# Expert tiles of a graph and mixture-of-experts layer: where the token rows are turned and when a result is scattered

### What does this kernel compute?

```python
# x: 2048 x 512; 64 experts, top 2; w1, w3: 512 x 256, w2: 256 x 512 for each expert
x = x + gnn(layernorm(x))                  # x @ W, messages of 32768 edges, segment sum, relu
xf = layernorm(x)
scores = sigmoid(xf @ gate_w.T)
top_scores, top_idx = top_k(scores, 2)     # then normalised, times 2.5
buf[e, pos] = xf[token]                    # the rows of each expert
h = silu(buf[e] @ w1[e]) * (buf[e] @ w3[e])
y = h @ w2[e]
routed[token] = sum over 2 of score * y[e, pos]
x = x + shared(xf) + routed
```

### What does the change do?

TensorE's `step` turns token rows of tile c+2 between `down` of tile c-1 and `h_transpose` of tile c, where before it turned those of tile c+1 ahead of `up`. ScalarE's and VectorE's copies of the turned rows move to follow, behind their part of the hidden rows. One more tile's rows are turned ahead of the first step, and the last two steps turn none. GpSimd scatters the result of tile t-5, where before it was t-4, behind the gather of tile t; the staging columns grow from 8 to 9.

```diff
--- before.py
+++ after.py
@@ -56,7 +56,7 @@
 FIXED_STEPS = EXPERTS // DEEP - 2
 CHOOSE_STEPS = 4
 PLACE_STEPS = 2
-Y_LAG = 4
+Y_LAG = 5
 
 
 class Steps:
@@ -165,7 +165,7 @@
         g_hi, g_lo = gw_hi, gw_lo
         ht_hi, ht_lo = gw_hi, gw_lo
 
-        stage = sb("stage", [P, 2 * DEEP], u32)
+        stage = sb("stage", [P, DEEP + Y_LAG], u32)
         node_iota = onehot[:].bitcast(fp32)
         node_iota_i = work[:, 1024:2048].bitcast(i32)
         bias_hi = sb("bias_hi", [1, D], f32r)
@@ -509,7 +509,7 @@
 
             def y_scatter_late(i, c):
 
-                s = c % 2
+                s = (PLAIN_TILES - Y_LAG + c) % 2
                 pool.wait_ge(ey_evac, DEEP * i + (PLAIN_TILES - Y_LAG + 3 + c))
                 pool.tensor_copy(stage[:, DEEP + c:DEEP + c + 1], rows_tab[:, bass.ds(DEEP * i + (PLAIN_TILES - Y_LAG + c), 1), 1]
                                  ).then_inc(ystaged, 1)
@@ -524,7 +524,7 @@
                     pool.wait_ge(tables, 2)
                 if t >= Y_LAG:
                     pool.wait_ge(ey_evac, t - Y_LAG + 3)
-                    y_scatter(t % 2, rows_tab[:, t - Y_LAG, 1:2])
+                    y_scatter((t - Y_LAG) % 2, rows_tab[:, t - Y_LAG, 1:2])
             pool.wait_ge(experts_known, 1)
             late = pool.value_load(groups[0:1, 1:2], min_val=1, max_val=(MAX_TILES - PLAIN_TILES) // DEEP)
             with pool.Fori(0, late) as i:
@@ -761,17 +761,18 @@
                 last.then_inc(ey_ready, 1)
 
             def step(b, c, x_ahead=True, before=True):
-                if x_ahead:
-                    x_transpose(b, c + 1)
                 up(b, c)
                 if before:
                     down(b, c - 1)
+                if x_ahead:
+                    x_transpose(b, c + 2)
                 h_transpose(b, c)
 
             boundary(TILES)
             boundary(TILES + 1)
             x_transpose(0, 0)
             boundary(TILES + 2)
+            x_transpose(0, 1)
             step(0, 0, before=False)
             pe.wait_ge(tile_c, 1)
             for j in range(2):
@@ -787,7 +788,7 @@
                     step(DEEP * g, c)
             rest = DEEP * middle
             step(rest, 1)
-            step(rest, 2)
+            step(rest, 2, x_ahead=False)
             step(rest, 3, x_ahead=False)
             down(rest, 3)
 
@@ -931,12 +932,12 @@
 
             def step(b, c, before=True, ahead=2):
 
-                if ahead >= 1:
-                    x_high(b, c + 1)
                 silu(b, c)
                 if ahead == 2:
                     split13(b, c + 2)
                 h_high(b, c)
+                if ahead == 2:
+                    x_high(b, c + 2)
                 if before:
                     store(b, c - 1)
                 if ahead >= 1:
@@ -952,6 +953,7 @@
             act.wait_ge(y_ready, TILES)
             split2(0, 0)
             split13(0, 1)
+            x_high(0, 1)
             step(0, 0, before=False)
             for c in range(1, DEEP + 1):
                 step(0, c)
@@ -1418,13 +1420,13 @@
                                 ).then_inc(eh_ready, 1)
 
             def step(b, c, ahead=2):
-                if ahead >= 1:
-                    x_low(b, c + 1)
                 split2(b, c)
                 gated(b, c)
                 if ahead == 2:
                     split13(b, c + 2)
                 h_low(b, c)
+                if ahead == 2:
+                    x_low(b, c + 2)
 
             boundary(TILES + 1)
             split13(0, 0)
@@ -1433,6 +1435,7 @@
             x_low(0, 0)
             split13(0, 1)
             boundary(TILES + 3)
+            x_low(0, 1)
             step(0, 0)
             spare_rows()
             with v.Fori(0, FIXED_STEPS) as g:
```

### Where does the old version spend its time?

The page is one execution under the profiler, slowest core; times in us unless marked ns, Lnnn a source line. Parts: engine busy times, 40 slices in busy tenths (PEclk is TensorE's granted clock), DMA queues, the critical chain, the costliest instruction groups (busy, mean ns, idle before and its releaser), DMA issues.

```text
span 1050.4 us, 18136 instructions
## 1 busy us (share of the span) xinstructions
PE 919.1 (88%) x3750; PEld 642.4 (61%) x3752; DVE 809.1 (77%) x1810; ACT 538.4 (51%) x936; POOL 641.8 (61%) x573
## 2 busy tenths in 40 slices
PE   5499999159999999999999996999999999999850
PEld 3366665025666666666666675777777777777630
DVE  7788889147877777777777856878888888888657
ACT  0287888032433333333333304777788777777630
POOL 3577777577776756666666762456655565555630
PEclk8799999688999999999999988999999999999985
DMA  9464111277776656565666362899999999987739
GB/s 351 113 169 121 31 31 32 74 200 214 206 207 184 196 145 178 171 174 175 174 178 175 102 251 86 298 318 321 336 336 339 327 339 348 319 328 243 274 115 391
DMA packets 86174, 225.11 MB, mean 214 GB/s; under 512 B 19743, under 2 KB 29983, under 8 KB 85634
## 3 DMA queue, kind: packets, MB, share of 16 engines
q1 hardware_dynamic: 45042, 131.62, 34.9%
q0 software_dynamic: 35328, 84.21, 27.4%
q10 hardware_dynamic: 5776, 8.98, 2.6%
HBM read 202.38 MB, written 39.12 MB: 230 GB/s over the span
## 4 chain that ended last, share of the span: by engine, by line
PE 50%; POOL 15%; DMA 12%; issue 8%; DVE 8%; ACT 5%; DVEq 0%; ACTq 0%; POOLq 0%; SPq 0%
PE psum L719 12%; POOL sort_dram L462 12%; DMA rows<-xn_dram,rec 8%; PE psum L296 8%; PE psum L298 8%; PE psum L297 7%; ACT sw_hi L900 4%; PE psum L715 4%; PE psum L716 3%; DVE sw_lo L1393 2%; POOL ys_dram L507 2%; PE psum L731 2%; POOL rows L483 1%; DVE acc L1459 1%; DVE acc L1454 1%
## 5 line engine op out<-in xcount | busy, mean ns | idle before, releaser
L483 POOL DMA_INDIRECT rows<-hw_dram,scan x256 | 261.8, 1023 | 128.8 <-issue 76.1
L867 ACT ACTIVATE gw_hi<-rows,scan x158 | 110.8, 720 | 265.5 <-PE psum L716 227.6
L296 PE MATMUL psum<-sw_hi,xt_hi 128*128 128x512 f32 x448 | 187.1, 418 | 3.8 <-DVE acc L1314 3.8
L298 PE MATMUL psum<-sw_lo,xt_hi 128*128 128x512 f32 x448 | 179.4, 400 | 0.0
L297 PE MATMUL psum<-sw_hi,xt_lo 128*128 128x512 f32 x448 | 179.2, 400 | 0.0
L719 PE MATMUL psum<-rows,row_w 128*128 x316 | 164.2, 602 | 0.0
L507 POOL DMA_INDIRECT ys_dram<-scratch,rec x56 | 84.5, 1509 | 129.9 <-ACT scratch L930 102.6
L462 POOL DMA_INDIRECT sort_dram<-rec,rows x112 | 125.6, 1121 | 56.5 <-issue 33.8
L1289 DVE SCALAR_TENSOR_TENSOR gw_lo<-rows,scan,gw_hi x158 | 118.3, 749 | 34.0 <-issue 17.3
L1393 DVE TENSOR_TENSOR sw_lo<-rows,sw_hi 128x2048 fp32r<-128x2048 f32 x48 | 110.1, 2293 | 38.4 <-ACT sw_hi L900 38.4
L715 PE MATMUL psum<-gw_hi,row_oh 128*128 x158 | 105.2, 666 | 11.9 <-DVE gw_lo L1289 11.9
(11 more groups left out here) (268 smaller groups left out, 1843.8 us busy)
## 6 DMA issues: line engine op xcount, KB each, us to landing
rows<-in_L_ffn_w_dram SPq DMA_DIRECT2D x144, 512.0 KB, 6.5
scan<-in_L_ffn_w_dram SPq DMA_DIRECT2D x48, 512.0 KB, 6.4
ys_dram<-zeros SPq DMA_DIRECT2D x4, 2048.0 KB, 11.0
rows<-ys_dram SPq DMA_DIRECT2D x12, 512.0 KB, 8.0
acc<-in_x_dram SPq DMA_DIRECT2D x1, 4096.0 KB, 13.6
hw_dram<-scratch ACTq DMA_DIRECT2D x16, 256.0 KB, 4.1
rows<-hw_dram,scan POOLq DMA_INDIRECT x256, 3.7
xn_dram<-scratch ACTq DMA_DIRECT2D x16, 256.0 KB
```

Of the source, the lines that this page charges most:

```text
L296: pe.matmul(o, a_hi, b_hi, start=first, stop=False)
L298: return pe.matmul(o, a_hi, b_lo, start=False, stop=last)
L483: pool.indirect_dma_start(ring[:, PAIR * j + r], None, hw_dram, bass.IndirectOffsetOnAxis(sdst[:, t:t + 1], 0)).then_inc(gathered[j], 16)
L867: nc.scalar.activation(g_hi[:, bass.ds(((q + b) % 2) * 2 + s, 1), :], ring[:, bass.ds((q % QUADS_RING) * QUAD + 2 * s, 1), :], ACT.Copy, s ...
```

### What were the times without the change?

| what | value |
|---|---|
| time, median of 3 runs | 1055.29 us (1052.83 to 1057.33) |
| profiled execution | 1052.15 us, span 1050.4 us |
| TensorE, matmuls (PE) busy | 919.1 us, 88% |
| VectorE (DVE) busy | 809.1 us, 77% |
| ScalarE (ACT) busy | 538.4 us, 51% |
| GpSimd (POOL) busy | 641.8 us, 61% |
| silu of the expert tiles (L923) | 64 in the span, 48 of them from 720 to 980 us |
| gather of token rows, issue to landing, 720 to 980 us | 6.9 us median |
| one split of w1 and w3: ScalarE (L900), VectorE (L1393) | 1898 ns, 2293 ns |

### Did it help?

Change in run time: -1.6%.

The kernel takes 1035.64 us (median of 4 runs, 1034.71 to 1038.36) against 1054.41 us before (1052.83 to 1057.33): a ratio of 0.9836, 95% interval 0.9808 to 0.9865, or 18.8 us less by the medians. The forecast was 1040 us, 1031 to 1051.

What follows compares the result with a forecast made beforehand. The prediction took a two-tile loop of engines to set the step, with DMA close behind; 0.47 plus 0.15 us per two steps made 19 us over some 62 tiles, cut to 15 for later landings: 1040 us, range 1031 to 1051.

Steps and rivals of the forecast that it cites:

- a loop of engines over two tiles: Expert stage: up, silu, ScalarE's and VectorE's weight splits, gate product, turn of hidden rows, then up two tiles on; sets the step.
- last stretch: TensorE from the turn of hidden rows to up of tile c+2; the 0.47 us turn of token rows lay in it.
- the waits for gathered rows: TensorE's waits before turning token rows, 7.3 us in 48 tiles; the change was to take them out.
- The lead: Time from a gather's issue until its rows are needed; forecast to grow from about 5 us to about 10.
- fuller DMA engines: Expert stage: DMA busy share would have to rise from 0.91 to 0.97, losing part of the 19 us to later landings.
- both terms: Per two steps: 0.47 us for the moved turn and 0.15 us of ended waits, together 0.3 us a tile.
- Strongest way to no gain: DMA engines already full at 0.91: weight loads and scatters land later, ScalarE waits, time stays about 1053 us; within 0.5%: 0.13.

### Why was the prediction right?

**Main cause.** The step was set by a loop of engines over two tiles, and the turn of token rows, 0.47 us on TensorE, lay in its last stretch, between the turn of hidden rows and the up product. The change moves it to where TensorE waited for the gate product anyway. The clearest numbers for this come from two kernels with half of the weight rows left out, in which the DMA engines are busy for only 0.60 to 0.63 and nothing waits for weights or token rows: the steps were 5.45 us with the old order and 5.22 us with the new one, 0.23 us a tile, half of 0.47 us, as a loop over two tiles gives. The two differ in the scatter's lag as well, but with no wait for token rows the lag has nothing left to give. With all weights, and the later scatter in both, the kernel with the old place of the turn took 1048.36 us and the one with the new place 1035.64 us: 12.7 us of the 18.8 us by the medians, about 10 us by the ratios. In the traces of these kernels the turn gave 6.3 us of the 12.0 us gained in tiles 4 to 56 and the later scatter 5.8; waits for weights took 5.1 us back. The copies of the turned rows on ScalarE and VectorE moved together with the turn; no run moved the turn without them.

**The scatter's lag.** The prediction said that the longer lag lets POOL gather a tile further ahead and so ends the waits for gathered rows, worth 0.15 us in two steps. With the scatter one tile later alone the time was 1048.36 us, 5.8 us less than the kernel before beside it (1054.14 us), and the steps went from 5.55 to 5.44 us; the waits for rows, 10.3 us before in tiles 4 to 56, were gone. That is 0.11 us a tile, half as much again as the 0.075 of the forecast. The lead grew as forecast: the rows were turned 7.3 us after the start of their gather before and 11.0 us after it with both parts (medians of tiles 4 to 56).

**What the prediction did not say: the two parts need each other.** The turn's new place with the old lag made the kernel slower than before, 1075.94 us. Rows landed 6.9 us after their gather began and were turned 7.0 us after it (medians); the turn waited 47.4 us for them in 52 tiles, and through the turn the store, the scatter and the next gather waited too. The forecast had the lag as a second gain; it is the condition of the first.

**The sum.** Forecast was 0.3 us a tile, 19 us over 62 tiles, less some 4 us that fuller DMA engines would take back: 15 us, or 0.24 us a tile. In the traces both terms have about their size. With half of the weight rows left out, the steps of the changed kernel were 5.55 - 5.22 = 0.33 us shorter than before. With all weights they were 5.32 us: ScalarE waits 8.9 us for weights, a load lands 11.6 us after its issue, where it took 6.3 us in the kernel before (medians, 700 to 940 us), and tiles 4 to 56 take 5.1 us longer than with half of the rows. That leaves 0.23 us a tile, 12.0 us in these 52 steps. The DMA engines' share rose from 0.92 to 0.95 in them, not to 0.97.

The whole time fell by more, 18.8 us by the medians and 17.0 us between the two traced executions, and the forecast has no term for the rest. Of the 17.0 us, 6.3 lie ahead of tile 4, where the code is the same and the granted clock differed (0.86 before, 0.90 after, from 200 to 300 us): in the traced pair that part is luck. For the other executions the split is not known. The kernel with half of the weight rows took 1035.79 us, no less than the kernel with all of them, though it did not wait for weights; what its expert stage gained in the trace was lost ahead of it (tile 4 came at 678.95 us, not 669.76). Whether the other executions of the kernel after wait for weights as the traced one did stays open.

**Step lengths.** The forecast read 5.42 us before and 5.1 us after; the silu rows give 5.55 and 5.32. The first was 260 us divided by 48 silus, but only 47 of them start from 720 to 980 us (the 48th comes by 990): from 721.83 to 975.63 us they make 46 steps of 5.52 us. The second carries this on, since 5.52 less 0.31 is 5.21; 5.22 us was measured where no load was late, and waits for weights make up the other 0.10. The longest wait of TensorE that is left is that of `down` for VectorE's low part of the hidden rows, 14.7 us in tiles 4 to 56 of the kernel after and still 12.9 us with half of the weight rows.

**Strongest way to no gain.** It was that the DMA engines are full at a share of 0.91 and give nothing more. The engines gave 343 GB/s in tiles 4 to 56 after the change, at a share of 0.95, and 330 GB/s before. And with half of the weight rows left out the old order still took 1045.08 us and steps of 5.45 us: the DMA engines cost the kernel before its late rows, about what the lag alone gave back.

### What carries over to other kernels?

Where several engines are all nearly busy, follow one tile from engine to engine and find the loop that closes; work of the same engine that lies in it but could be done at a wait outside it is worth its duration divided by the tiles that the loop spans (here 0.47 us gave 0.23 us a tile). Before work is moved earlier, look at what feeds it: here the move alone cost 21.8 us, because the gather had no more lead, and one tile of lag on another engine turned that into a gain. Count steps between like events of a timeline, not events in a window, and read the gain in the stage that was changed: here 6.3 of the 17.0 us between the two traced executions lay ahead of it.

### What did the runs show of the hardware?

Halving the weight bytes by loading 64 of the 128 partitions hardly relieved the DMA engines: in tiles 4 to 56 of the kernel after they moved 199 GB/s at a busy share of 0.91, against 343 GB/s at 0.95 with all partitions. Halving them by rows, with all partitions kept, moved the same 199 GB/s at 0.63. From 700 to 940 us a load landed after 8.3 us in the first case and 3.8 us in the second (medians); this part of the queues' view is of the two kernels in that order:

```profile
rows<-in_L_ffn_w_dram SPq DMA_DIRECT2D x104, 256.0 KB, 8.3
```

```profile
rows<-in_L_ffn_w_dram SPq DMA_DIRECT2D x102, 256.0 KB, 3.8
```

In the kernel before, the loads of 64 partitions even made the whole 10 us slower (1064.29 us): gathered rows landed after 8.1 us and not 6.9, and the turn's waits for them grew from 10.3 to 31.8 us in tiles 4 to 56. In the kernel after with such loads, gathered rows landed 10.0 us after their issue (median), and nothing waited for them: there the turn comes 10.9 us (median) after the start of the gather.

```profile
rows<-xn_dram,rec POOLq DMA_INDIRECT x46, 10.0
```

The Trainium skill, page SBUF — State Buffer, section Door 1: The DMA port swizzle, says that partitions 0 to 63 reach only 8 of the 16 ports of SBUF that DMA goes through, and its table has 196 GB/s for 1 MiB to them against 328 GB/s to all 128. The traces agree in direction: the same bytes in the same time kept the engines busy for 0.91 and for 0.63; the ports themselves no run here shows.
